# Linear attention between two expert layers: the total kept in the PSUM bank of the carried part

**Profiler page.** One profiled execution on the slowest core, in us unless ns is written; L12 is line 12 of the kernel. 1 busy time (PEld: TensorE's weight loads), 2 busy tenths in 40 slices (PEclk: granted clock), 3 DMA queues, 4 the chain that ended last, 5 costly groups with the idle time before them and its releaser, 6 DMA issues.

```text
span 1507.1 us, 34377 instructions
## 1 busy us (share of the span) xinstructions
PE 1247.7 (83%) x9065; PEld 1085.9 (72%) x9066; DVE 908.9 (60%) x2565; ACT 762.6 (51%) x2531; POOL 868.7 (58%) x909
## 2 busy tenths in 40 slices
PE   4327999999999937699999996338999999999936
PEld 4327999999999926365555565237999999999925
DVE  4895444444444447499999997894444444444446
ACT  3404555556555546454444434304555555555555
POOL 0005777677667622498888890006777677767522
PEclk8758999999999976699999998758999999999976
DMA  7511111111111153000000001201111111111165
GB/s 185 170 80 31 45 46 44 44 46 46 44 42 48 41 148 88 1 1 1 0 0 0 1 1 43 70 1 38 44 46 44 44 46 44 44 42 48 37 178 168
DMA packets 83278, 78.79 MB, mean 52 GB/s; under 512 B 11424, under 2 KB 72480, under 8 KB 82848
## 3 DMA queue, kind: packets, MB, share of 16 engines
q1 hardware_dynamic: 65824, 42.04, 9.7%
q0 software_dynamic: 17408, 36.24, 8.5%
HBM read 47.28 MB, written 30.97 MB: 52 GB/s over the span
## 4 chain that ended last, share of the span: by engine, by line
PE 25%; issue 13%; DVE 9%; DVEq 4%; POOL 4%; ACT 3%; DMA 1%; POOLq 0%; ACTq 0%; SPq 0%
PE psum L450 7%; PE psum L453 6%; PE psum L461 6%; DVEq L1018 3%; POOL kv L776 2%; PE psum L518 2%; POOL x L783 1%; DVE hot_place L973 1%; ACT squares L651 1%; DVE ln L1071 1%; DVE ln L1027 1%; PE psum L497 1%; DVE wide L1138 1%; POOL wide L789 1%; ACT slot_sq L628 1%
## 5 line engine op out<-in xcount | busy, mean ns | idle before, releaser
L1042 DVE TENSOR_TENSOR act_t<-silu,psum 128x512 f32<-128x512 f32 x272 | 186.7, 686 | 293.5 <-ACT silu L623 293.3
L754 POOL DMA_INDIRECT out_dram<-slot_out,scatter_now x272 | 269.7, 992 | 162.2 <-DVE slot_out L1047 74.5
L747 POOL DMA_INDIRECT slot_h<-h_dram,gather_now x272 | 275.6, 1013 | 86.7 <-issue 70.8
L450 PE MATMUL psum<-slot_ht,ln 128*128 128x128 f32 x2176 | 298.9, 281 | 14.3 <-DVE ln L1027 11.1
L453 PE MATMUL psum<-slot_ht,ln_t 128*128 128x128 f32 x2176 | 289.1, 276 | 0.0
L461 PE MATMUL psum<-w_down,act_t 128*128 x2176 | 287.6, 275 | 1.2 <-DVE act_t L1042 1.2
L450 PEld LDWEIGHTS psum<-slot_ht,ln 128*128 128x128 f32 x2176 | 265.9, 193 | 30.3 <-DVE ln L1027 30.3
L453 PEld LDWEIGHTS psum<-slot_ht,ln_t 128*128 128x128 f32 x2176 | 266.5, 193 | 0.0
L461 PEld LDWEIGHTS psum<-w_down,act_t 128*128 128x128 f32 x2176 | 264.8, 192 | 1.6 <-issue 1.6
L623 ACT ACTIVATE silu<-psum 128x512 f32<-128x512 f32 x272 | 161.8, 595 | 174.7 <-PE psum L453 174.7
L1027 DVE COPY ln<-w_gate 128x512 f32 x272 | 115.1, 424 | 133.1 <-PE psum L453 129.2
(11 more groups left out here) (186 smaller groups left out, 1733.3 us busy)
## 6 DMA issues: line engine op xcount, KB each, us to landing
wide<-out_dram SPq DMA_DIRECT2D x64, 264.0 KB, 3.2
h_dram<-h SPq DMA_DIRECT2D x32, 256.0 KB, 2.2
slot_h<-h_dram,gather_now POOLq DMA_INDIRECT x272, 2.6
out_dram<-slot_out,scatter_now POOLq DMA_INDIRECT x272, 2.3
out_x<-x SPq DMA_DIRECT2D x16, 256.0 KB, 3.1
w_gate<-in_wg SPq DMA_DIRECT2D x1, 2048.0 KB, 8.1
w_up<-in_wu SPq DMA_DIRECT2D x1, 2048.0 KB, 12.5
w_down<-in_wd SPq DMA_DIRECT2D x1, 2048.0 KB, 16.9
```

The source lines that it names most:

```text
L450: pe.matmul(psum[:, 1 + u % 2, c * P:(c + 1) * P], gate_now[:, u % 2, c * P:(c + 1) * P], slot_ht[:, u % 2, :], start=True, stop=True)
L747: pool.indirect_dma_start(out=slot_h[:, u % 4, :], out_offset=None, in_=h_dram[:, :], in_offset=bass.IndirectOffsetOnAxis(ap=gather_now[:, ...
L754: pool.indirect_dma_start(out=out_dram[:, :], out_offset=bass.IndirectOffsetOnAxis(ap=scatter_now[:, u:u + 1], axis=0), in_=slot_out[:, u ...
L1042: dve.tensor_tensor(act_t[:, u % 2, :], silu[:, u % 2, :], psum[:, 3 + u % 2, :], ALU.mult).then_inc(act_done, 1)
```

**Old kernel.**

| what | us |
|---|---|
| median of 3 runs | 1506.19 (1504.38 to 1506.8) |
| the profiled execution: its own time / its span | 1509.09 / 1507.1 |
| 620 to 900 us, most of attention: PE, DVE, POOL, ACT busy | 264.0, 262.5, 243.7, 131.7 of 280 |
| granted clock of PE in that stretch, share of full speed | 0.96 |

**Reference program.**

```python
def _phi(x):
    return jax.nn.elu(x) + 1.0
...
def step(carry, inp):
    S, z = carry
    qi, ki, vi = inp
    scores = jnp.einsum('bqd,bkd->bqk', qi, ki)
    scores = jnp.where(mask, scores, jnp.zeros((), scores.dtype))
    num = jnp.einsum('bqk,bkd->bqd', scores, vi) + jnp.einsum('bqd,bde->bqe', qi, S)
    kcum = jnp.cumsum(ki, axis=1) + z[:, None, :]
    den = jnp.sum(qi * kcum, axis=-1, keepdims=True)
    out = num / den
    S2 = S + jnp.einsum('bkd,bke->bde', ki, vi)
    z2 = z + ki.sum(axis=1)
    return ((S2, z2), out)
...
x = x + 0.5 * _L0_ffn_ref(_layernorm(x, axis=-1), ...)
x = x + _L0_attn_ref(_layernorm(x, axis=-1), ...)
x = x + 0.5 * _L0_ffn_ref(_layernorm(x, axis=-1), ...)
```

**Patch.** The sum of the two parts is written back into bank 7 instead of `intra`, and the reciprocals and the division read it there. So PE may overwrite bank 7 with the next tile's carried part only after the division (`att_ready`), and `intra` is free again after the addition (`total_done`). Apart from that, SP waits for the landing of its stores of h after the barrier of that stage, and ahead of the next one.

```diff
@@ -313,9 +313,9 @@
                 if layer == 0:
                     for dst, name in ((wg, "wg"), (wu, "wu"), (wd, "wd")):
                         sp.dma_start(dst[:, :], d[name]).then_inc(experts_loaded, 16)
+                end_stage(sp, stage)
                 for p in range(2):
                     sp.wait_ge(h_stored[p], 8 * (off + GROUPS))
-                end_stage(sp, stage)
                 end_stage(sp, stage + 1)
@@ -520,7 +520,7 @@
                 def read_state(i, u):
                     pe.wait_ge(q_t_ready, i + 1)
                     wait(pe, state_ready, i)
-                    wait(pe, total_done, i)
+                    wait(pe, att_ready, i)
                     pe.matmul(psum[:, 7, 0:HEADS * HV], q_t[:, u % 4, :], state[:, (u + 3) % 4, :], start=True, stop=True).then_inc(inter_done, 1)
@@ -1141,22 +1141,22 @@
                 def reduce_sums(i, u):
                     dve.wait_ge(halved, i + 1)
-                    wait(dve, att_ready, i - 1)
+                    wait(dve, total_done, i - 1)
                     dve.tensor_reduce(intra[:, u % 2, :], read[:, u % 2, :].rearrange("p (n d) -> p n d", d=HD)[:, :, 0:HD // 2],
                                       AX.X, ALU.add).then_inc(reduced, 1)
 
                 def add_inter(i, u):
                     dve.wait_ge(reduced, i + 1)
                     dve.wait_ge(inter_done, i + 1)
-                    dve.tensor_tensor(intra[:, u % 2, :], intra[:, u % 2, :], psum[:, 7, 0:HEADS * HV], ALU.add).then_inc(total_done, 1)
+                    dve.tensor_tensor(psum[:, 7, 0:HEADS * HV], psum[:, 7, 0:HEADS * HV], intra[:, u % 2, :], ALU.add).then_inc(total_done, 1)
 
                 def invert(i, u):
                     dve.wait_ge(total_done, i + 1)
-                    both = intra[:, u % 2, :].rearrange("p (h e) -> p h e", h=HEADS)
+                    both = psum[:, 7, 0:HEADS * HV].rearrange("p (h e) -> p h e", h=HEADS)
                     dve.reciprocal(recip_den[:, u % 2, :], both[:, :, HD]).then_inc(den_done, 1)
 
                 def divide(i, u):
-                    both = intra[:, u % 2, :].rearrange("p (h e) -> p h e", h=HEADS)
+                    both = psum[:, 7, 0:HEADS * HV].rearrange("p (h e) -> p h e", h=HEADS)
                     dve.wait_ge(den_done, i + 1)
```

**Estimate beforehand.** The prediction took DVE to set the pace in attention, with PE and POOL close behind. It summed 14 us from attention and 3 us from the barrier to 17 us, giving 1489 us, range 1478 to 1500.

**After the run.** Change in run time: -1.2%.

| | before | after |
|---|---|---|
| median of the runs, us | 1506.49 (1504.38 to 1507.37, 4 runs) | 1488.03 (1486.17 to 1489.48, 4 runs) |
| ratio | | 0.988 (95%: 0.9868 to 0.9893) |
| span of the profiled execution, us | 1507.1 | 1486.3 |
| DVE busy over the span, us | 908.9 | 876.7 |

The account below looks back on a forecast made before the run.

Parts of the forecast that it names:

- The main cause: Attention stage, DVE's division of 845 ns: 0.6 us of it is a wait for POOL, striking operations with both inputs in SBUF.
- The division's new length and DVE's work: Attention, total in PSUM: the division takes about 0.25 us, so 58 x 0.6 us = 35 us of DVE work goes.
- How much of it reaches the end: Attention: 14 us of DVE's 35 us counted as gain; POOL can gain 17 us, PE's idle time is 16 us.
- PE's idle time as a cap: Attention stage: PE's idle time, 16 us by the table, set beside POOL's 17 us when counting the gain.
- The later release of the carried part's bank: Attention, PE: costs nothing, as the carried part's matmul starts at 763.57 and the shorter division is done by 762.8.
- The barrier: Barrier after the h stores, both layers: about 3 of DVE's 6.5 us of waiting come back without the stores' landing.
- The strongest way to the other side: Attention: division keeps its length, three PSUM accesses cost 0.1 us each, DVE's tile grows 0.3 us: 1523 us; slower: 0.04.

**Why the prediction was right.**

The prediction was 1489 us, 17 us less than before; measured were 1488.03 us, and 18.5 us less.

**The main cause** of the gain is that DVE's division, with the total and the reciprocals both in SBUF, was held up by whatever POOL instruction ran beside it. With one input in PSUM it isn't. With the reciprocals alone put into PSUM and the total left in SBUF, the division took 273 ns instead of 845 and the kernel 1490.65 us against 1506.27; with the attention part of the change alone the kernel took 1490.02. The prediction read this from one tile. The trace of the kernel before shows it in more: 61 of its 64 divisions started beside a POOL instruction, and each of them ended 0.14 or 0.15 us after that instruction, whether 0.2 or 1.3 us of it were left. The other three, with POOL idle, took 0.28 us. Two of the 61, and one of the three:

```profile
824.19 0.46 POOL L783 TENSOR_TENSOR x<-x,b_o 128x128 f32 x1
824.29 0.50 DVE L1162 TENSOR_TENSOR att<-intra,recip_den 128x128 f32<-128x128 f32 x1
...
828.65 1.41 POOL L789 TENSOR_TENSOR wide<-wide 128x576 f32<-128x576 f32 x1
828.73 1.48 DVE L1162 TENSOR_TENSOR att<-intra,recip_den 128x128 f32<-128x128 f32 x1
```

```profile
911.29 0.28 DVE L1162 TENSOR_TENSOR att<-intra,recip_den 128x128 f32<-128x128 f32 x1
```

The same instruction takes 0.50, 1.48 or 0.28 us; 824.29 + 0.50 lies 0.14 after POOL's end at 824.65, and 828.73 + 1.48 lies 0.15 after 830.06. So about 0.57 us of the mean 845 ns were a wait counted as busy time. The Trainium skill states this in "SBUF — State Buffer", sections "Who interferes with whom" and "Summary: rules for kernel authors": a DVE instruction with two SBUF inputs contends with a GpSimd (POOL) instruction that reads SBUF, and the second to issue blocks until the first is done. The trace agrees in all 61 divisions, with the 0.14 to 0.15 us above. It differs in one instruction of the changed kernel, `shift`, which waited for four POOL instructions in a row, three of them begun after it; there the measurement decides (last section).

**The division's new length and DVE's work.** The forecast was 0.25 us and 35 us of work gone; measured were 0.28 us, and 32.2 us less of DVE's busy time over the whole span (908.9 to 876.7).

**How much of it reaches the end.** The forecast was 14 of the 35 us, under what POOL (17 us) and PE (16 us) had idle; it was picked below these two caps, not worked out. Measured were 14.9 us between the first and the last division (273.2 to 258.3 us), the same with the attention part alone (258.2) and with the reciprocals alone in PSUM (258.7), and 0.6 us with the barrier's part alone (272.6). So a little under half of the 32 us reached the end, and the rest became DVE's idle time: in attention its waits for ACT's exponentials grew from 21.6 to 36.8 us.

The 14.9 us are a net figure, and that 14 came so near is in part luck. Three tiles, at 662 to 681 us in the changed kernel, took 18.5 us there and 14.5 before, and all the others together gained 18.9. In the first of the three, `shift`, another DVE instruction with both inputs in SBUF, took 4.06 us, and 0.17 in the kernel before. With POOL's addition of the output bias left out it took 0.37 us there and the three tiles 13.4. The forecast had no term for this loss.

The next limit in part of the tiles is PE: three of every eight took 4.06 us with and without POOL's addition, and 3.8 to 3.9 without the matmul on PE that adds the biases of q, k and v. It isn't PE in all of the stage: leaving out POOL's addition took 7.2 us off the changed kernel (5.0 of them in the stage, behind that one `shift`), leaving out PE's bias matmul 7.5, and both 14.4.

**A weak step: PE's idle time as a cap.** PE's idle time fell far less than the time did. In the kernel before, 620 to 900 us held 1,090 matmul records with 264.0 us busy and 16.0 idle; after, 620 to 884 us held 1,087 with 252.6 busy and 11.4 idle. Most of the 16 us by which the stretch shrank came off PE's busy time, at a granted clock of 0.98 against 0.96. Modelled ends of matmuls and the clock both move busy time, so the idle remainder was no bound. The estimate landed well, but PE's idle time isn't the reason.

**The later release of the carried part's bank.** The forecast was no cost. In one tile, at 761 us, the matmul comes 1.4 us after the division. Over the stage, PE's three waits of this kind are 3.5 us in all, on the division, where they were 2.9 us on the addition. As forecast, it costs almost nothing.

**The barrier.** SP now waits for the landing of its stores after the barrier, and the forecast was that 3 of DVE's 6.5 us of waiting at the two barriers would go. In the trace DVE's waits fell by 2.9 us in the second expert layer (3.7 to 0.8) and by 0.5 in the first (2.8 to 2.3), 3.4 in all. Moving that wait alone made the kernel 4.4 us faster (2.9 to 6.0), and with it put back the changed kernel took 1490.02 us instead of 1488.03.

**The strongest way to the other side** was a division that kept its length, with three PSUM accesses 0.1 us longer each. The addition took 13 ns more and the reciprocals the same as before. The 1523 us named for it are added up slightly wrong: 64 tiles of 0.3 us are 19.2 us, which makes 1525, or 1522 with the barrier's 3 us taken off.

**What to carry to other kernels.**

Where an elementwise DVE instruction is several times longer than another of the same size, set its end beside POOL's instructions: if it ends a fixed short time after them, its duration is a wait. Then see whether one of its inputs can stay in PSUM, where it perhaps already is, ahead of asking for less arithmetic. Look for the remaining instructions of the same kind too: here one that was left, `shift`, took back about 4 of the 18.9 us. Count as gain only what the next engines have left: here a little under half of DVE's freed time came through.

**What the runs showed of the hardware.**

- A small instruction is held up as well. In the kernel before, `shift`, with 128x8 elements from two SBUF inputs, took 1.84 us beside POOL's products, and ended 0.03 us after them; with no POOL instruction beside it, at the start of attention, it took 0.17 us:

```profile
813.93 2.20 POOL L776 TENSOR_TENSOR kv<-phi,v_one 128x1152 f32<-128x1152 f32 x1
814.32 1.84 DVE L1110 SCALAR_TENSOR_TENSOR shift<-mean_var,rstd 128x8 f32<-128x8 f32 x1
```

- A held instruction doesn't always get in when the POOL instruction beside it ends. In the changed kernel this `shift` began beside POOL's addition, which ended at 662.85, and ended itself only at 666.78, 0.02 us after the fourth POOL instruction:

```profile
662.40 0.45 POOL L783 TENSOR_TENSOR x<-x,b_o 128x128 f32 x1
...
662.72 4.06 DVE L1110 SCALAR_TENSOR_TENSOR shift<-mean_var,rstd 128x8 f32<-128x8 f32 x1
...
662.81 1.40 POOL L789 TENSOR_TENSOR wide<-wide 128x576 f32<-128x576 f32 x1
...
664.18 2.17 POOL L776 TENSOR_TENSOR kv<-phi,v_one 128x1152 f32<-128x1152 f32 x1
...
666.31 0.45 POOL L783 TENSOR_TENSOR x<-x,b_o 128x128 f32 x1
```

Six other executions of `shift` in this trace ended 0.02 or 0.03 us after the one POOL instruction that they began beside. The long one returns near the same place with the wait for the stores put back (4.09 us), with the reciprocals alone in PSUM (3.96) and without PE's bias matmul (4.90). Why POOL's next instructions went ahead of it isn't shown.
- From its first statistics to its first division, attention took one of two lengths, 35.9 us (granted clock 0.76) or 38.6 us (0.69), in the six traces that keep PE's bias matmul, with and without the change. A comparison of two single traces can be off by this 2.7 us, more than half of what the barrier's part brings.
